# Fixed PSUM banks for the heads of an attention, an earlier store of rotated queries, and two query projections in the opening of attention

## What was changed

Projection 4 moves ahead of the first head's row scores, into banks 0 and 1. Projection 5 moves from slot 4 of the first head to where projection 4 was, behind the turn of the first head's maxima; its rotation on VectorE and GpSimd moves with it. From the first slot on, each result of a head has a fixed bank: columns in 2, 3 and 4, row scores of 640 columns and more in 4 and 5 or in 6 and 7, the shorter ones in 6, 7, 5, 6 (for head 1: 4, 6, 5, 7), the turned maxima in 5, the projections in 4 and 6. The first head's row scores take banks 2 to 7 in turn and no longer 0 to 7. The stores of the split queries 4 and 5 are issued ahead of `spread_inverse` of the head before, and no longer behind it.

```diff
--- before.py
+++ after.py
@@ -51,11 +51,20 @@
 TURN_AT = 6
 DVE_LOW = BLOCKS[4:9]
 POOL_LOW = tuple(b for b in BLOCKS if b not in DVE_LOW)
-PROJECT_AT = {(0, 4): 5, (3, 4): 6, (4, 4): 7, (7, 4): 8, (8, 4): 9}
+PROJECT_AT = {(3, 4): 6, (4, 4): 7, (7, 4): 8, (8, 4): 9}
 HIGH_AT = {(0, 4): 4, (1, 2): 5, (3, 9): 6, (4, 9): 7, (7, 9): 8, (8, 9): 9}
 LOW_AT = {(0, 6): 4, (1, 5): 5, (3, 11): 6, (4, 11): 7, (7, 11): 8, (8, 11): 9}
 STORE_LATE = {0: 4, 1: 5}
+COL_BANK = (2, 3, 2, 3, 2, 3, 4, 2, 3, 4, 2, 3)
+TURN_BANK = 5
 STORE_FIRST = {4: 6, 5: 7, 8: 8, 9: 9}
+
+
+def row_bank(u, i):
+
+    if i >= 4:
+        return 4 + 2 * (i % 2)
+    return ((4, 6, 5, 7) if u == 1 else (6, 7, 5, 6))[i]
 
 
 def rows_at(u, n):
@@ -561,10 +570,11 @@
             def h_ready(k, h):
                 pe.wait_ge(*at("h_lo_done", (k * NHALF + h + 1) * ND))
 
-            def project(k, col):
+            def project(k, col, banks=(None, None)):
 
                 for e in range(2):
-                    b = bk.take(pe, ("rope", k, e), until=at("rope_a", 2 * k + e + 1))
+                    b = bk.take(pe, ("rope", k, e), until=at("rope_a", 2 * k + e + 1),
+                                at=banks[e])
                     h, c = k % 2 if k >= 4 else k // 2, col + e * P
                     split_mm(ps[:, b, :], lambda a, q: wqkv[:, a, q, c:c + P],
                              lambda a, q: hT[:, a, q, h * HALF:(h + 1) * HALF], ND).then_inc(ready[b], 1)
@@ -582,7 +592,7 @@
             def score_rows(u, i):
 
                 g, r, n = u // GQ, u % QRING, (i + 1) * P
-                b = bk.take(pe, ("rows", u, i), 1 if n <= HALF else 2)
+                b = bk.take(pe, ("rows", u, i), 1 if n <= HALF else 2, at=row_bank(u, i) if u else None)
                 if u == 0 and i % 4 == 0:
                     pe.wait_ge(*at(f"first_rows{i // 4}", 16 * 4))
                 elif u and i == 0:
@@ -598,14 +608,15 @@
                 q.then_inc(ready[b], 1)
 
             def turn_maxima(u):
-                b = bk.take(pe, ("nm", u), until=at("nmr_done", u + 1))
+                b = bk.take(pe, ("nm", u), until=at("nmr_done", u + 1), at=TURN_BANK if u else None)
                 pe.wait_ge(*at("nm_done", u + 1))
                 tr(ps[0:NT, b, 0:P], nm[:, u % 2, :], ident[:, :]).then_inc(ready[b], 1)
 
             def columns(u, c, j):
 
                 lo, hi = max(c * HALF, j * P), (c + 1) * HALF
-                b = bk.take(pe, ("cols", u, c, j), until=at("exp_done", NBLK * u + 4 * c + j + 1))
+                b = bk.take(pe, ("cols", u, c, j), until=at("exp_done", NBLK * u + 4 * c + j + 1),
+                            at=COL_BANK[4 * c + j])
                 if c == 0 and j == 0:
                     if u == 0:
                         pe.wait_ge(*at("first_cols", 16 * 4))
@@ -681,7 +692,7 @@
                 score_mask(u, *cols)
                 if (u, n) in PROJECT_AT:
                     k = PROJECT_AT[u, n]
-                    project(k, QCOL + (k // 2 - 1) * GQ * HD)
+                    project(k, QCOL + (k // 2 - 1) * GQ * HD, (4, 6))
                 if n == TURN_AT and u + 1 < HEADS:
                     turn_maxima(u + 1)
                 if not narrow:
@@ -837,11 +848,12 @@
                 project(2, KCOL)
                 project(3, QCOL)
                 project_values(1)
+                project(4, QCOL + GQ * HD, (0, 1))
+                bk.low = 2
                 for i in range(NT):
                     score_rows(0, i)
                 turn_maxima(0)
-                project(4, QCOL + GQ * HD)
-                bk.low = 2
+                project(5, QCOL + GQ * HD, (4, 6))
                 for u in range(HEADS):
                     for n in range(NBLK):
                         slot(u, n)
@@ -1442,6 +1454,7 @@
                     row_maxima(0, i)
                 negate(0)
                 rotate(4)
+                rotate(5)
                 for u in range(HEADS):
                     for n, blk in enumerate(BLOCKS):
                         for w, i in rows_at(u, n):
@@ -1791,10 +1805,10 @@
                         load_sums(u - 1)
                     if u + 1 < HEADS:
                         load_maxima(u + 1)
+                    if u in STORE_LATE:
+                        store(STORE_LATE[u])
                     if u:
                         spread_inverse(u - 1)
-                    if u in STORE_LATE:
-                        store(STORE_LATE[u])
                 load_sums(HEADS - 1)
                 spread_inverse(HEADS - 1)
                 if bi + 1 < B:
```

## The computation

```python
def _L1_attn_ref(hidden_states, Wq, Wk, Wv, Wo):
    H, HKV, D = (16, 4, 64)
    q = (hidden_states @ Wq).reshape(b, s, H, D).transpose(0, 2, 1, 3)
    k = (hidden_states @ Wk).reshape(b, s, HKV, D).transpose(0, 2, 1, 3)
    v = (hidden_states @ Wv).reshape(b, s, HKV, D).transpose(0, 2, 1, 3)
    q = _apply_rope(q, cos, sin)
    k = _apply_rope(k, cos, sin)
    qg = q.reshape(b, HKV, G, s, D)
    scores = jnp.einsum('bkgqd,bkpd->bkgqp', qg, k) * scale
    scores = jnp.where(causal, scores, jnp.float32(-1e+30))
    probs = jax.nn.softmax(scores, axis=-1)
    out = jnp.einsum('bkgqp,bkpd->bkgqd', probs, v).reshape(b, H, s, D)
    return out.transpose(0, 2, 1, 3).reshape(b, s, H * D) @ Wo
```

## Where the time went without the edit

| | |
|---|---|
| Time, median of 3 runs | 1838.81 us (1836.48 to 1840.58) |
| The profiled execution | 1836.53 us, span 1834.7 us |
| TensorE matmul busy | 1728.4 us (94%) |
| VectorE busy | 1395.2 us (76%) |
| ScalarE busy | 1001.5 us (55%) |
| GpSimd busy | 695.3 us (38%) |
| Share of the chain that ended last | PE 65%, DVE 14%, ACT 5%, issue 5%, DMA 3% |

### Profiler output for the unedited kernel

One profiled execution on the slowest core, in us unless ns is written; L12 is line 12 of the kernel. 1 busy time (PEld: TensorE's weight loads), 2 busy tenths in 40 slices (PEclk: granted clock), 3 DMA queues, 4 the chain that ended last, 5 costly groups with the idle time before them and its releaser, 6 DMA issues.

```text
span 1834.7 us, 27253 instructions
## 1 busy us (share of the span) xinstructions
PE 1728.4 (94%) x9228; PEld 1410.0 (77%) x9228; DVE 1395.2 (76%) x2615; ACT 1001.5 (55%) x2162; POOL 695.3 (38%) x729
## 2 busy tenths in 40 slices
PE   8999799999999799999999979999999988999998
PEld 5888577788887677778888857778888776777887
DVE  6888778875678878887478777887667887888754
ACT  2415477776334367777441437777824344677852
POOL 1142445543231444444224144554314234445332
PEclk8999899999999999999999979999999998999999
DMA  7400534432610163353160054434143006445311
GB/s 290 188 19 1 151 98 133 133 72 51 235 58 1 38 173 102 93 140 75 45 266 1 1 133 116 130 95 112 42 172 133 1 3 176 117 110 133 71 30 52
DMA packets 88961, 183.09 MB, mean 100 GB/s; under 512 B 28848, under 2 KB 41969, under 8 KB 85752
## 3 DMA queue, kind: packets, MB, share of 16 engines
q1 hardware_dynamic: 84370, 169.55, 32.2%
q10 hardware_dynamic: 4454, 11.81, 2.1%
HBM read 124.41 MB, written 46.94 MB: 93 GB/s over the span
## 4 chain that ended last, share of the span: by engine, by line
PE 65%; DVE 14%; ACT 5%; issue 5%; DVEq 4%; DMA 3%; ACTq 2%; POOL 2%; SPq 0%; POOLq 0%
PE ps L455 10%; PE ps L620 7%; PE ps L596 6%; PE ps L625 6%; PE ps L655 6%; PE ps L652 6%; PE ps L650 6%; PE ps L853 4%; PE ps L783 3%; PE ps L737 2%; PE ps L721 2%; DVE gT L1424 2%; DVE oT L1316 2%; DVE psplit L1305 2%; DVE ps L1295 2%
## 5 line engine op out<-in xcount | busy, mean ns | idle before, releaser
L1562 POOL TENSOR_TENSOR psplit<-pT,psplit 128x384 fp32r<-128x384 f32 (+3 forms) x320 | 301.8, 957 | 420.3 <-ACT psplit L992 419.8
L1295 DVE CUSTOM_DVE_ANT_0 ps<-ps,mrow 128x128 f32<-128x128 f32 (+7 forms) x512 | 381.7, 768 | 96.2 <-PE ps L596 94.4
L992 ACT ACTIVATE psplit<-ps 128x512 fp32r<-128x512 f32 (+3 forms) x768 | 373.7, 487 | 0.0
L991 ACT ACTIVATE pT<-ps 128x512 f32<-128x512 f32 (+3 forms) x512 | 256.6, 501 | 142.0 <-PE ps L635 99.7
L620 PE MATMUL ps<-qhh,khl 128*128 128x512 f32 (+3 forms) x768 | 271.6, 354 | 11.6 <-DMA q<-nmr 7.6
L596 PE MATMUL ps<-khl,qhh 128*128 128x512 f32 (+3 forms) x768 | 235.7, 371 | 39.7 <-DMA qhh<-psplit 25.1
L650 PE MATMUL ps<-psplit,vhi 128*65 128x512 f32 (+3 forms) x768 | 264.6, 345 | 0.0
L625 PE MATMUL ps<-q,k 65*128 65x512 f32 (+3 forms) x768 | 261.9, 341 | 0.0
L655 PE MATMUL ps<-psplit,vhi 128*65 128x512 f32 (+3 forms) x768 | 259.6, 338 | 0.0
L652 PE MATMUL ps<-psplit,vlo 128*65 128x512 f32 (+3 forms) x768 | 258.8, 337 | 0.0
L620 PEld LDWEIGHTS ps<-qhh,khl 128*128 128x128 f32 x768 | 145.2, 189 | 61.5 <-DVE mx L1295 12.3
(11 more groups left out here) (217 smaller groups left out, 3236.0 us busy)
## 6 DMA issues: line engine op xcount, KB each, us to landing
qhh<-q_scratch SPq DMA_DIRECT2D x112, 256.0 KB, 5.1
q_scratch<-hrow SPq DMA_DIRECT2D x24, 1024.0 KB, 7.1
mix<-inverse_scratch SPq DMA_DIRECT2D x64, 256.0 KB, 3.6
q<-q_scratch SPq DMA_DIRECT2D x56, 256.0 KB, 4.4
Kf<-kf_scratch SPq DMA_DIRECT2D x3, 3072.0 KB, 17.5
khl<-k_scratch SPq DMA_DIRECT2D x24, 256.0 KB, 7.9
sgn<-sgn_scratch SPq DMA_DIRECT2D x6, 1024.0 KB, 10.5
in_w<-in_w_scratch SPq DMA_DIRECT2D x3, 1536.0 KB, 7.1
```

What stands on the lines that cost most here:

```text
L991: A(full(n)[:, 0:hi - lo], ps[:, b, 0:hi - lo], ACT.Exp, scale=SCALE)
L992: A(psplit[:, n % PRING, 0, 0:hi - lo], ps[:, b, 0:hi - lo], ACT.Exp, scale=SCALE)\
L1295: V.tensor_tensor_reduce(out=v, in0=v, in1=mrow[:, L - n:L], scale=1.0, scalar=-3e38, op0=ALU.add, op1=ALU.max, accum_out=mx[:, u % 2, i:i ...
L1562: G.tensor_tensor(psplit[:, n % PRING, 1, 0:m], full(n)[:, 0:m], psplit[:, n % PRING, 0, 0:m].bitcast(F32), ALU.subtract)\
```

## Measured

Run time went down by 1.6%.

The changed kernel took 1809.02 us in the median of four runs (1808.89 to 1811.37), against 1838.16 us for the kernel before, also in the median of four; the ratio is 0.9843, 95% interval 0.9826 to 0.9861.

What follows compares the result with a forecast made beforehand. TensorE was taken as the bound in a head's slots, so only ending its waits counts; 9 + 5 + 4 = 18 us off gave a forecast of 1821 us, range 1811 to 1832.

Steps and rivals of the forecast that it cites:

- Projections: Opening of each batch: projection 4 fits the first-load wait, projection 5 takes its old place; 9 us net over four batches.
- Early store: Head 2, row scores of head 4: the earlier store lets the queries' loads go about 1.3 us sooner; 5 us over four batches.
- Fixed banks: Column weight loads, 12.3 us of waits on VectorE's maxima: columns no longer take a bank soon after row scores; 4 us.
- The strongest case against it: Slots 0 to 5: columns alternating two banks wait for exponentials, 0.35 us per head, 22 us against 14, about 1847 us; slower 0.04.

## Review

### Why the prediction fell short: right parts, two of them mis-sized

**The main cause.** The changed kernel took 1809.0 us against 1838.2 us. The largest part of the 29 us is the fixed PSUM banks, and in them one dependence. A head runs in 12 slots, one for each block of score columns, and in between TensorE computes row scores of a later head, whose maxima VectorE reads. The score columns of slot 4 no longer take a bank that still holds the row scores of block 6. With that one bank put back and all else as changed, the kernel took 1824.9 us, 15.8 us more, and 60 weight loads waited 15.3 us in all on the maxima; heads without a projection went from 13.43 us back to 13.73.

**Three terms, sized by adding the parts one after another.** With the early store alone the kernel took 0.9951 of the time before; with the fixed banks added, 0.9883; with the two projections added, which is the changed kernel, 0.9843. In us of 1838 these are 9, 12.5 and 7. By the intervals of the ratios the first is uncertain by 3 us and the others by 6, so the traces have to support the sizes: the intervals between the turns of the heads' maxima repeat to some hundredths of a us.

- *Projections: 9 us forecast, 7 measured, 4 when moved alone.* The forecast put projection 4 into the wait for the first load, and projection 5 into projection 4's old place. Both happened: of the old wait of 6.3 us, 2.6 are now a wait for ScalarE ahead of the projection, 3.1 the projection, and 0.6 or less is left behind it. The forecast had no term for the batch change, where the move cost 1.2 us at each of three (told below).
- *Early store: 5 us forecast, 9 measured, 13 with the fixed banks.* The cause was right: the row named ScalarE, but the load that stood behind the store ended the wait. The forecast let the load go 1.3 us sooner, at the end of exponentials that it put too late. They end with head 1's last slot, at about 682.5 us in the trace before, where the store landed at 688.79 and the load was issued at 688.85. With the store alone moved, the load was issued at 684.54 us, 4.3 us sooner, and the whole wait went: the interval from head 2 to head 3 fell by 1.8 us a batch.
- *Fixed banks: 4 us forecast, 12.5 measured behind the early store, 15.8 by putting one bank back.* This is the step that failed most. In the traces the banks, added behind the early store, took 13.8 us off the intervals from head 0 to head 14. The forecast named the right kind of wait but took its size from one line of the page, and then cut it to a third. As a wait of the kernel before (who waited for whom: us in total, times, longest):

```profile
PEld ps L620 <- DVE mx L1295: 12.3, 33, 0.7
```

Only 17 of these 33, 3.2 us in all, stand in slot 4, 0.16 to 0.23 us each. The other 16, 9.1 us, stand in slot 2 of heads 4, 5, 8 and 9, behind the projections. The heads from 10 on have no wait in the list, and yet their slots 3 and 4 are as long as those of the heads that have one. The dependence is in 60 heads, and it costs more than its listed idle time: the first matmul of slot 4 took 0.34 us to the next one's start instead of 0.28, and slots 3 and 4 together took 0.31 us more in every head without a projection. The trace before shows it from slot to slot: slot 3 streams 1792 columns through TensorE (two score matmuls, mask and three value matmuls of 128, and 1024 of row scores), slot 2 2304, and yet slot 3 took 1.18 us and slot 2 1.07.

**The parts are not additive.** Each alone gave 8, 9 and 4 us, 21 in sum, together 29. Most of the difference lies in one place, the interval from head 2 to head 3, where TensorE waits for the late load. With the fixed banks alone it grew by 4.9 us over four batches: TensorE waited 1.4 us longer in all, since the load kept its time and TensorE came to it sooner, and in three of the four batches the granted clock fell to half for 3.4 us behind a wait of 1.6 to 2.0 us, which cost 1.5 us each time. With the early store added, the wait and the half clock were gone, and the interval fell to the changed kernel's 65.0 us.

**What the forecast did not see: a shifted count.** Projection 4 takes banks 0 and 1 by number, so the count of banks in turn is two behind at the end of attention, and the expert layer's last result falls into bank 0, which the next batch's first projection takes. TensorE then waits until VectorE has read it. The stretch from the expert layer's first matmul to that projection took 29.2 us with the projections alone, and 27.9, as before, with the fixed banks of the heads alone. Moving the count by two behind attention brought it from 29.2 back to 27.9 us at each of three batch changes, 3.7 us in sum, in a kernel that took 1802.0 us. The change thus left part of its gain on the table.

**The strongest case against it happened, in small.** The forecast's way to a slower kernel was that columns in two alternating banks would wait for exponentials in every head. They do, 16 times for 0.52 us:

```profile
PE ps L631 <- ACT psplit L1004: 8.3, 16, 0.5
```

This line is from the waits of TensorE in the changed kernel. All 16 stand at the start of the head behind one with a projection, where ScalarE also splits the projection (one operation of 1.06 us). They stand in heads 4, 5, 8 and 9, the same heads whose 16 waits on maxima are gone, and the intervals that hold them still got shorter, 17.6 to 17.4 us. In the other heads no wait of a column for an exponential is listed.

### What to carry to other kernels

When several kinds of result share buffers in turn, work out which kind's buffer each request gets, for a whole period: a pattern of singles and pairs can put the same request every time on a buffer that is still being read. The Trainium skill, Perfetto Trace Analysis, section "Optimization Strategy", says that a gap which repeats on the engine that should be saturated can mean too few buffers for the next tile; here the gap repeated, and it went with no buffer added, only another one chosen. The Trainium skill, Perfetto Trace Analysis, section "Matmuls", advises to rotate independent matmul groups through different banks. The fixed banks still do that from one result to the next; here columns in three of them were faster than in a rotation over six, so it also counts what the next bank last held.

Size a short wait that repeats by the lengths of the slots from start to start over all repetitions, not by the total of a listed wait. And when a part is sped up ahead of a transfer with its own timing, move that transfer too: the fixed banks gave 8 us without the early store, and the store 13 us behind them instead of 9. A wait made a little longer can cost more than its length: here 1.4 us of longer waits came with 4.6 us of half clock.

A change from buffers in turn to fixed ones also moves whatever takes its buffer in turn later; look at the joints between stages behind it.

### What the runs showed of the hardware

TensorE's granted clock fell to half, 1.2 of 2.4 GHz, in stretches in or after its waits in the opening, and not at the same places in each batch. In the second batch before, it fell during a wait of 6.3 us (630.8 to 637.1 us) and was at 0.50 from 635.5 to 649.1 us, when head 0 had not begun. In the changed kernel it stayed at 1.00 there and fell at 642, behind waits of 1.84 and 2.71 us. The changed kernel's windows, with the granted clock behind the busy times:

```profile
638.00:642.00 4.00, 1.02 (x5) 0.49 (x5) 3.91 (x10) 0.00 (x0) 0.00 (x0) 1.00 0.98 266
642.00:646.00 4.00, 4.00 (x12) 3.13 (x12) 3.17 (x3) 0.79 (x2) 1.97 (x2) 0.57 0.87 260
```

It was at 0.50 once more from 649.3 to 652.6 us, and that is inside head 0. The interval from the opening to slot 6 of head 0 took between 14.7 and 16.6 us in the four batches of the changed kernel, and between 13.2 and 15.3 in the one whose count of banks was moved, with the same instructions in that stretch. In the fourth batch these are 16.6 us, with the clock at 0.50 from 1506.1 to 1509.3 and from 1512.9 to 1519.6 us, against 13.2 us from 1500.4 us on, with the clock at 0.50 until 1503.2 and at 1.00 from there. How far the projections' move shifts the low clock is not settled by these runs.

Inside attention the clock fell only behind the wait for the late load, and not by the length of that wait alone: with the fixed banks alone it fell to 0.50 behind waits of 2.02, 2.01 and 1.62 us and stayed at 1.00 behind another of 2.02; with the projections alone it fell once, behind 1.60 us, and stayed at 1.00 behind 1.80; in the kernel before it stayed at 1.00 behind 1.86.
